# Expert outputs of a mixture-of-experts kernel: plain scatter with gated combine at the end, or scatter with addition of gated rows

## The chip, the cores and the metric

The kernel runs on one NeuronCore of one Trainium2 chip. The metric is device time in microseconds for one execution of the whole kernel. The core has a matmul engine (TensorE, in profiles PE, with its weight loads as PEld), a vector engine (VectorE, DVE), an activation engine (ScalarE, ACT), a general engine (GpSimd, POOL) and a queue engine that only issues transfers (SyncE, SP). Sixteen DMA engines move the data. Each engine works through its own instructions in program order. They meet only at semaphores, and a waiting instruction holds up everything behind it on its own engine.

## The reference

The model is one cross-attention layer followed by one mixture-of-experts feed-forward layer, on 4096 tokens of width 256 in float32. Of the attention only this matters here: it gives each token its new value `x`. The feed-forward layer is, in short:

```python
shared = silu(x_flat @ shared_w1.T) @ shared_w2.T            # hidden 1024
top_k_gates, top_k_idx = top_k(x_flat @ gate_w.T, 2)          # 2 of 8 experts for each token
top_k_gates = softmax(top_k_gates, axis=1)
expert_out[t, e] = silu(x_flat[t] @ experts_w1[e].T) @ experts_w2[e].T
selected[t] = sum over the token's two experts of gate * expert_out
x = x + shared + selected                                     # x_flat is layernorm(x)
```

So every token passes through the shared network and through two of eight experts. The two expert outputs are scaled by the gates and added to the token's row.

## The kernel before, in words

**Tiles.** The feed-forward work is cut into 52 tiles of 256 token rows, counted by `tau`. A shared tile takes 256 consecutive tokens, and there are 16 of them. A routed tile takes 256 "slots" that belong to one expert (32 pure tiles) or two half tiles of 128 slots of two experts (4 mixed tiles), 36 in all. `SH1 = 12` shared tiles come first (tau 0 to 11), then the 36 routed tiles (tau 12 to 47; `j = tau - SH1`), then 4 shared tiles (tau 48 to 51). While the first shared tiles run, the routing is worked out and the experts' weights are loaded, transposed and split in two float16 parts, 72 banks in all.

**Beats.** A tile has 4 beats, g = 0 to 3. In a beat TensorE does `up(tau, g)` (12 matmuls into a hidden bank, line 728), and then a `down` of two beats ago (12 matmuls, line 744): `down(tau - 1, 2)` at g = 0, `down(tau - 1, 3)` at g = 1, `down(tau, 0)` at g = 2 and `down(tau, 1)` at g = 3. ScalarE takes each hidden bank through two activations, and VectorE makes its low part (line 1416, or 1421 for a mixed tile). So the output of a tile is complete only within beat 1 of the next tile. There VectorE's `finish(tau - 1)` moves it out of its bank: `expert_rows` for a routed tile into one of two buffers `ybuf` (lines 1403 and 1406), `add_shared` for a shared tile straight into `xres`, the residual in SBUF (line 1392). The semaphore `y_done` tells of it, and `down(tau, 0)` waits for it, since there is a single output bank.

**Rows of a routed tile.** The normalised rows of all tokens lie in a DRAM tensor `ln_rows`. GpSimd's `gather_rows(j)` fetches the 256 rows of tile j by two indirect DMAs (line 506, one for each half h of 128 rows) into one of two buffers `xg`. SyncE's `rows_gathered(tau)` waits for both halves and transposes them by two DMAs (line 360) into one of two buffers `xT`. `up(tau, 0)` on TensorE waits for both transposes (`xt_in`).

**Expert outputs.** GpSimd's `scatter_outputs(j)` waits for `y_done` of tile j and writes its two halves by two indirect DMAs (line 513) to a DRAM tensor `expert_rows`. This has one row for each pair of token and choice, 8192 rows and some for empty slots. The order on GpSimd is written out: gather of tile j + 2 (both halves), then scatter of tile j (both halves). When the last routed tile is scattered, SyncE loads all of it back in 32 loads of 256 KB (line 390, eight buffers `grow`). `combine(i)` on VectorE multiplies the two rows of each token by its two gates and adds them to `xres`, two instructions for each of 32 groups of 128 tokens (line 1380), three groups a beat from beat 4 of the last shared tiles on. SyncE stores the result in 16 stores of 256 KB (line 398). The gates are worked out at beat 54, in the routed part.

**The table of slots.** While the shared tiles run, 64 small indirect DMAs of GpSimd (line 478) write each token's row number to its slot in a DRAM table `slot_rows`. The table is read back, turned by TensorE, and gives the rows to gather (`tok`) and the rows to scatter to (`yrow`).

## Time and profile before

| | us |
|---|---|
| median of 3 executions | 825.37 (823.55 to 827.49) |
| the profiled execution | 830.09 |
| its span, first to last instruction | 828.0 |

| engine | busy us | share of the span |
|---|---|---|
| PE | 734.7 | 89% |
| PEld | 647.8 | 78% |
| ACT | 437.8 | 53% |
| DVE | 391.8 | 47% |
| POOL | 278.4 | 34% |

The profiled execution took 2.1 us more than its span and 4.7 us more than the median. Busy shares are means over stages that differ. The attention and the first shared tiles take the first 377 us, the routed tiles lie between 377 and 768 us, and the last four shared tiles and the combine take the rest. A wait is written behind a row in square brackets, as the idle time before it and what ended that.

### The profile page before, as it was taken

What the parts mean: (1) busy time and instruction counts of PE and PEld (TensorE: products, weight loads), DVE (VectorE), ACT (ScalarE), POOL (GpSimd) and SP (SyncE); (2) the same over time, 40 slices, a digit from 0 to 9 for tenths busy, and PEclk for the clock granted to TensorE, in tenths of its full rate; (3) what the DMA queues carried; (4) which work ended last, traced back from release to release, by engine and by line L of the source; (5) the groups of instructions that cost most, each with busy time, mean ns of one, the idle gap of its engine ahead of it and who ended that gap; (6) DMA issues with size and microseconds to landing.
All of it is one profiled execution on the core that took longest, in us unless ns stands there. A gap on an engine that the chain in (4) does not pass through costs nothing.

```text
span 828.0 us, 17776 instructions
## 1 busy us (share of the span) xinstructions
PE 734.7 (89%) x6175; PEld 647.8 (78%) x6175; DVE 391.8 (47%) x914; ACT 437.8 (53%) x778; POOL 278.4 (34%) x338
## 2 busy tenths in 40 slices
PE   4989867984689979787999999999999999989976
PEld 3878757873478768676888888888888888877865
DVE  3456756765286354444333333333333333323497
ACT  2166645663276576654555555555555555555532
POOL 1000143353517555431444443444443333321100
PEclk9797988697889999989999999999999999999999
DMA  9302233220427767402222222223332222221396
GB/s 282 107 6 87 75 97 89 84 81 29 122 66 109 82 79 114 65 16 64 65 78 78 78 78 78 77 75 76 76 78 77 75 75 77 78 59 40 100 330 239
DMA packets 101353, 75.31 MB, mean 91 GB/s; under 512 B 63255, under 2 KB 93976, under 8 KB 101272
## 3 DMA queue, kind: packets, MB, share of 16 engines
q1 hardware_dynamic: 81816, 38.49, 19.7%
q10 hardware_dynamic: 10496, 16.78, 8.8%
q0 software_dynamic: 8960, 18.92, 7.6%
q8 instruction: 57, 0.93, 0.5%
q14 instruction: 24, 0.20, 0.1%
HBM read 42.62 MB, written 17.90 MB: 73 GB/s over the span
## 4 chain that ended last, share of the span: by engine, by line
PE 58%; issue 15%; DVE 9%; DMA 8%; POOL 6%; ACT 3%; POOLq 0%; SPq 0%; ACTq 0%; DVEq 0%
PE bank L744 25%; PE bank L728 25%; DMA stage<-in_L_ffn_experts_w_dram 3%; DMA rout<-in_L_ffn_experts_w_dram 3%; DVE xres L1380 3%; POOL wts L460 2%; POOL slot_rows L478 1%; PE bank L675 1%; POOL wts L465 1%; ACT wts L838 1%; PE bank L657 1%; PE bank L696 1%; DVE wts L1109 1%; ACT wts L925 1%; DVE work L1416 1%
## 5 line engine op out<-in xcount | busy, mean ns | idle before, releaser
L744 PE MATMUL bank<-wts,work 128*128 (+1 forms) x2496 | 316.0, 278 | 44.6 <-DVE xres L1392 26.0
L728 PE MATMUL bank<-work,wts 128*128 128x256 f16 (+1 forms) x2688 | 320.4, 269 | 11.2 <-DMA work<-stage 5.0
L744 PEld LDWEIGHTS bank<-wts,work 128*128 128x128 f16 x2496 | 245.5, 99 | 82.1 <-issue 30.5
L728 PEld LDWEIGHTS bank<-work,wts 128*128 (+1 forms) x2688 | 254.7, 99 | 45.5 <-issue 9.5
L984 ACT ACTIVATE work<-bank,tab 128x512 f32<-128x512 f32 (+1 forms) x224 | 145.1, 655 | 223.4 <-PE bank L728 219.8
L1416 DVE SCALAR_TENSOR_TENSOR work<-work,tab 128x512 f16<-128x512 f32 x192 | 143.7, 749 | 208.6 <-ACT work L989 208.0
L513 POOL DMA_INDIRECT expert_rows<-stage,yrow x72 | 78.8, 1094 | 234.5 <-DVE stage L1406 184.1
L989 ACT ACTIVATE work<-work,tab 128x512 f16<-128x512 f32 (+1 forms) x224 | 153.1, 690 | 6.8
L506 POOL DMA_INDIRECT stage<-ln_rows,tok x72 | 70.2, 976 | 35.5 <-issue 21.3
L925 ACT ACTIVATE wts<-bank,wscale 128x512 f16<-128x512 f32 x72 | 48.5, 679 | 57.4 <-DVE wscale L1095 37.0
L478 POOL DMA_INDIRECT slot_rows<-tokf,slot_u x64 | 65.6, 1025 | 29.6 <-issue 24.3
L1109 DVE SCALAR_TENSOR_TENSOR wts<-bank,wscale,wts 128x512 f16<-128x512 f32 x72 | 53.5, 748 | 19.8 <-ACT wts L925 19.1
L447 POOL PARTITION_ALL_REDUCE asq<-psq x18 | 7.2, 401 | 140.3 <-ACT wts L838 102.1
L1406 DVE TENSOR_SCALAR stage<-bank,tab 128x512 f32<-128x512 f32 x32 | 24.0, 750 | 53.8 <-PE bank L744 53.8
L675 PE MATMUL bank<-wts,work 77*128 77x266 f32 x128 | 39.9, 440 | 0.0
L460 POOL TENSOR_SCALAR wts<-xres,lgm,rstd 128x256 f32<-128x256 f32 x32 | 19.1, 596 | 43.2 <-issue 29.2
L1086 DVE TENSOR_TENSOR norm<-asq 128x1 f32<-128x1 f32 x18 | 2.8, 158 | 59.1 <-POOL asq L447 59.0
L666 PE MATMUL bank<-identf,work 128*77 128x128 f32 x64 | 14.5, 314 | 17.4 <-ACT work L908 17.4
L901 ACT ACTIVATE work<-work,negmax 128x154 f32<-128x154 f32 x32 | 13.4, 419 | 31.0 <-DVE negmax L1122 31.0
L657 PE MATMUL bank<-wts 128*128 128x154 f32 x128 | 27.9, 345 | 1.0 <-ACT wts L896 0.9
L1421 DVE SCALAR_TENSOR_TENSOR work<-work,tab 128x256 f16<-128x256 f32 x32 | 14.1, 482 | 30.3 <-ACT work L989 30.3
L675 PEld LDWEIGHTS bank<-wts,work 77*128 77x128 f32 x128 | 25.5, 222 | 3.2
(200 smaller groups left out, 567.2 us busy)
## 6 DMA issues: line engine op xcount, KB each, us to landing
stage<-in_L_ffn_experts_w_dram ACTq DMA_DIRECT2D x8, 1024.0 KB, 6.0
rout<-in_L_ffn_experts_w_dram ACTq DMA_DIRECT2D x8, 1024.0 KB
xres<-in_x_dram SPq DMA_DIRECT2D x4, 1024.0 KB, 11.0
ln_rows<-wts SPq DMA_DIRECT2D x32, 128.0 KB, 1.7
rout<-expert_rows SPq DMA_DIRECT2D x16, 256.0 KB, 4.7
stage<-expert_rows SPq DMA_DIRECT2D x16, 256.0 KB, 5.6
out_dram<-xres SPq DMA_DIRECT2D x16, 256.0 KB, 5.0
stage<-ln_rows,tok POOLq DMA_INDIRECT x72, 2.8
```

The source lines that it names most:

```text
L478: pool.indirect_dma_start(slot_dram, bass.IndirectOffsetOnAxis(slot_u[:, k, i:i + 1], 0), tokf[:, k, i:i + 1], None).then_inc(sm["scat"], 16)
L506: pool.indirect_dma_start(xg[:, j % 2, h, :], None, rows_dram, bass.IndirectOffsetOnAxis(tok[:, 2 * j + h:2 * j + h + 1], 0))\
L513: pool.indirect_dma_start(y_dram, bass.IndirectOffsetOnAxis(yrow[:, 2 * j + h:2 * j + h + 1], 0), ybuf[:, j % 2, h * D:(h + 1) * D], None) ...
L657: last = pe.matmul(pSC[i % 2][:, 0:C], xnT[:, i % 4, k, :], ktn[:, i // JT, k, :], start=(k == 0), stop=(k == 1))
L675: pe.matmul(q[:, 0:VW], pT[:, i % 2, r, :], vct[:, i // JT, r, :], start=(r == 0), stop=(r == 1))
L728: last = pe.matmul(pH[g][:, r * R + at:r * R + at + w], w1_part(part, sw, k, c * P, P), xT[tau % 2][:, sx, k, at:at + w], start=first, sto ...
L744: last = pe.matmul(pY[:, h * D:(h + 1) * D], hring[:, g, sh, r * R + h * P:r * R + (h + 1) * P], w2_part(off[h] if isinstance(off, tuple) ...
L925: act.activation(wflat[:, at:at + 512], q[:, :], ACT.Copy, scale=wscale[:, m, t:t + 1]).then_inc(sm["whi"], 1)
L984: halves(tau, lambda o_, i_, q, c: act.activation(o_, i_, ACT.Silu, scale=tab[:, q, c:c + 1]), sring[:, g % 2, :], pH[g][:, :], 0).then_in ...
L989: halves(tau, lambda o_, i_, q, c: act.activation(o_, i_, ACT.Copy, scale=tab[:, q, c:c + 1]), hring[:, g, 0, :], sring[:, g % 2, :], 1).t ...
L1109: dve.scalar_tensor_tensor(out=wflat[:, at + KD * HID:at + KD * HID + 512], in0=q[:, :], scalar=wscale[:, m, t:t + 1], in1=wflat[:, at:at ...
L1416: last = dve.scalar_tensor_tensor(out=hring[:, g, 1, :], in0=sring[:, g % 2, :], scalar=tab[:, 1, c:c + 1], in1=hring[:, g, 0, :], op0=ALU ...
```

## The change

The routed outputs are no longer stored one row for each choice and combined at the end. VectorE scales them by the gate when it moves them out of the bank, and GpSimd scatters them with addition into one row for each token in a DRAM tensor `expert_sums`.

- **Gate in the scale.** The table of slots carries two values a slot, token and gate (64 small DMAs as before, of 8 bytes a row). `turn_slots` turns two matrices and `slot_tokens` copies one more. The gates are worked out at beats 7 to 9, before the slots are scattered, and a half of a tile has 128 scales of its own. `expert_rows` therefore always takes two instructions of 256 columns, where a pure tile took one of 512.
- **Addition in DRAM.** `add_outputs(j, h)` on GpSimd writes one half by an indirect DMA with addition. Each one waits until the one before it has landed (`sum_st`), since two of them may touch the same row.
- **Order on GpSimd.** Gathers and additions alternate by halves: gather (j + 2, 0), add (j, 0), gather (j + 2, 1), add (j, 1). Before, they alternated by tiles.
- **Zeros.** `expert_sums` is filled with zeros by four 1 MB stores and a small one on SyncE's queue, during the attention.
- **The end.** SyncE loads the sums in 16 loads of 256 KB, and VectorE adds each with one instruction of 512 columns, two a beat. `SH1` is 13, so 13 shared tiles come first and 3 last.

```diff
-    SH1 = 12
+    SH1 = 13
...
-            for u in range(2):
-                sp.wait_ge(y_st[u], 32 * (ROUTED // 2))
-            for i in range(NT):
-                load_outputs(i)
...
+            sp.wait_ge(sm["sum_st"], 16 * HALVES)
+            for q in range(NT // 2):
+                load_sums(q)
+                if q == GROW - 1:
+                    next_rows(NF - 1)
+                if q >= GROW - 1:
+                    store_result(2 * (q - GROW + 1))
...
-            def gather_rows(j):
-                if j == 0:
+            def gather_rows(j, h):
+                if j == 0 and h == 0:
                     pool.wait_ge(sm["tok_ready"], 1)
-                    pool.wait_ge(sm["wt_ps"], 8 * NS - 4)
-                if j >= 2:
-                    pool.wait_ge(xt_in[j % 2], 32 * ((SH1 + j - 2) // 2 + 1))
+                    pool.wait_ge(sm["wt_ps"], 8 * NS)
+                tau = SH1 + j - 2
+                if j >= 2 and h == 0:
+                    pool.wait_ge(xt_in[tau % 2], 32 * (tau // 2 + 1))
+                pool.indirect_dma_start(xg[:, j % 2, h, :], None, rows_dram,
+                                        bass.IndirectOffsetOnAxis(tok[:, 2 * j + h:2 * j + h + 1], 0))\
+                    .then_inc(rows_in[j % 2], 16)
+
+            def add_outputs(j, h):
+
+                if h == 0:
+                    pool.wait_ge(sm["y_done"], SH1 + j + 1)
+                if j == 0 and h == 0:
+                    pool.wait_ge(sm["zero_st"], 16 * (B + 1))
+                if j + h > 0:
+                    pool.wait_ge(sm["sum_st"], 16 * (2 * j + h))
+                pool.indirect_dma_start(sum_dram, bass.IndirectOffsetOnAxis(yrow[:, 2 * j + h:2 * j + h + 1], 0),
+                                        ybuf[:, j % 2, h * D:(h + 1) * D], None, compute_op=ALU.add)\
+                    .then_inc(sm["sum_st"], 16)
...
-            gather_rows(0)
-            gather_rows(1)
-            for j in range(ROUTED):
-                if j + 2 < ROUTED:
-                    gather_rows(j + 2)
-                scatter_outputs(j)
+            for j in range(3):
+                for h in range(2):
+                    if j < 2:
+                        gather_rows(j, h)
+            for j in range(ROUTED):
                 for h in range(2):
+                    if j + 2 < ROUTED:
+                        gather_rows(j + 2, h)
+                    add_outputs(j, h)
...
+                if q == 2:
+                    link(dve.tensor_tensor(tab[:, q, 1:1 + HALVES], tab[:, q, 1:1 + HALVES], gate_rows, ALU.mult))
...
+            def combine(q):
+
+                dve.wait_ge(grow_in[q % GROW], 16 * (q // GROW + 1))
+                if added > q >= SH1:
+                    dve.wait_ge(sm["y_done"], ROUTED + q + 1)
+                two = xres[:, 2 * q:2 * q + 2, :]
+                dve.tensor_tensor(two, two, grow[q % GROW], ALU.add).then_inc(sm["comb_done"], 1)
...
                 if j >= 2:
-                    dve.wait_ge(y_st[j % 2], 32 * ((j - 2) // 2 + 1))
+                    dve.wait_ge(sm["sum_st"], 32 * (j - 1))
```

On GpSimd, at the start of the routed part, this stood in a row before: four gathers for tiles 0 and 1 (three of them in one row), then two gathers for tile 2, two scatters of tile 0, and so on.

```order
L506 DMA stage<-ln_rows,tok 128x512 [waits wt_ps,tok_ready]
L506 DMA stage<-ln_rows,tok 128x512 x3
L506 DMA stage<-ln_rows,tok 128x512 [waits xt_in0]
L506 DMA stage<-ln_rows,tok 128x512
L513 DMA expert_rows<-stage,yrow 17408x256 [waits y_done]
L513 DMA expert_rows<-stage,yrow 17408x256
L506 DMA stage<-ln_rows,tok 128x512 [waits xt_in1]
```

With the change the same place reads:

```order
L518 DMA stage<-ln_rows,tok 128x512 [waits wt_ps,tok_ready]
L518 DMA stage<-ln_rows,tok 128x512 x3
L518 DMA stage<-ln_rows,tok 128x512 [waits xt_in1]
L530 DMA expert_sums<-stage,yrow 4224x256 [waits zero_st,y_done]
L518 DMA stage<-ln_rows,tok 128x512
L530 DMA expert_sums<-stage,yrow 4224x256 [waits sum_st]
L518 DMA stage<-ln_rows,tok 128x512 [waits xt_in0]
L530 DMA expert_sums<-stage,yrow 4224x256 [waits sum_st,y_done]
```

The second gather of tile j + 2 has moved from in front of the wait for `y_done` of tile j to behind it and behind the first addition of tile j.

On VectorE, among the last shared tiles, the first two beats with a combine read so before (`rout` and `stage` hold the loaded rows, line 1392 is the output of a shared tile, line 1416 the low part of a hidden bank):

```order
L1380 SCALAR_TENSOR_TENSOR xres<-rout,gates,xres 128x256 [waits grow_in1]
L1380 SCALAR_TENSOR_TENSOR xres<-rout,gates,xres 128x256 [waits dchain]
L1380 SCALAR_TENSOR_TENSOR xres<-rout,gates,xres 128x256 [waits grow_in2]
L1380 SCALAR_TENSOR_TENSOR xres<-rout,gates,xres 128x256 [waits dchain]
L1392 SCALAR_TENSOR_TENSOR xres<-bank,tab,xres 128x512 [waits y_ps]
L1416 SCALAR_TENSOR_TENSOR work<-work,tab 128x512 [waits hi_done]
```

and so with the change:

```order
L1409 TENSOR_TENSOR xres<-xres,rout 128x512 [waits grow_in0]
L1409 TENSOR_TENSOR xres<-xres,rout 128x512 [waits grow_in1]
L1418 SCALAR_TENSOR_TENSOR xres<-bank,tab,xres 128x512 [waits y_ps]
L1439 SCALAR_TENSOR_TENSOR work<-work,tab 128x512 [waits hi_done]
L1409 TENSOR_TENSOR xres<-xres,rout 128x512 [waits grow_in2]
L1409 TENSOR_TENSOR xres<-xres,rout 128x512 [waits grow_in3]
```

A beat holds two instructions of combine where it held six.

## Rows read from the trace of the kernel before

**Rows 1.** Busy time by stretch: us, then each engine's, PEclk, DMA share, GB/s

```profile
205.00:377.00 172.00, 140.77 (x1163) 120.90 (x1163) 91.93 (x192) 101.43 (x161) 85.87 (x99) 0.93 0.51 82
377.20:379.70 2.50, 2.50 (x12) 1.77 (x13) 0.00 (x0) 0.00 (x0) 1.89 (x2) 0.50 0.51 113
609.20:619.68 10.48, 10.48 (x98) 9.39 (x96) 3.66 (x5) 5.64 (x9) 4.18 (x4) 1.00 0.39 77
800.00:818.00 18.00, 12.41 (x109) 10.78 (x110) 17.50 (x37) 5.64 (x8) 0.00 (x0) 0.97 1.10 375
```

**Rows 2.** Timeline of PE: start us, us, line, operation, count; two tile starts

```profile
609.20 1.47 PE L728 MATMUL bank<-work,wts 128*128 128x256 f16 x12
...
619.68 1.47 PE L728 MATMUL bank<-work,wts 128*128 128x256 f16 x12
```

**Rows 3.** Timeline of POOL: scatters, gather, and a scatter near the end

```profile
605.19 1.25 POOL L513 DMA_INDIRECT expert_rows<-stage,yrow  x1 [5.39 <-DVE stage L1406]
606.75 0.98 POOL L513 DMA_INDIRECT expert_rows<-stage,yrow  x1 [0.30 <-issue]
...
609.32 0.97 POOL L506 DMA_INDIRECT stage<-ln_rows,tok  x1 [0.30 <-issue]
...
774.76 1.22 POOL L513 DMA_INDIRECT expert_rows<-stage,yrow  x1 [9.35 <-DVE stage L1403]
```

**Rows 4.** Chain that ended last, in order of time: gather to first routed matmul

```profile
370.24 2.84 DMA stage<-ln_rows,tok
...
373.15 1.21 SPq L360
...
374.40 2.66 DMA work<-stage
...
377.19 2.74 PE bank L728 x12
```

**Rows 5.** Timeline of DVE: a tile's output leaves its bank, whole and in halves

```profile
614.64 0.75 DVE L1406 TENSOR_SCALAR stage<-bank,tab 128x512 f32<-128x512 f32 x1 [1.70 <-PE bank L744]
...
773.61 0.87 DVE L1403 TENSOR_SCALAR stage<-bank,tab 128x256 f32<-128x256 f32 x2 [1.70 <-PE bank L744]
```

**Rows 6.** Timeline of PE: the first matmuls of two mixed tiles

```profile
726.88 2.12 PE L728 MATMUL bank<-work,wts 128*128 128x128 f16 x24 [1.03 <-issue]
...
741.05 2.20 PE L728 MATMUL bank<-work,wts 128*128 128x128 f16 x24 [1.05 <-issue]
```

**Rows 7.** Timeline of DVE: the output of the mixed tile that started at 726.88

```profile
747.84 0.88 DVE L1403 TENSOR_SCALAR stage<-bank,tab 128x256 f32<-128x256 f32 x2 [1.86 <-PE bank L744]
```

**Rows 8.** Timeline of PE at and behind long waits, which stand in brackets

```profile
294.52 2.44 PE L744 MATMUL bank<-wts,work 128*128 128x256 f16 x12 [4.17 <-DVE xres L1392]
...
299.25 1.47 PE L744 MATMUL bank<-wts,work 128*128 128x256 f16 x12
...
353.75 2.72 PE L744 MATMUL bank<-wts,work 128*128 128x256 f16 x12 [4.24 <-DVE xres L1392]
...
359.68 1.49 PE L744 MATMUL bank<-wts,work 128*128 128x256 f16 x12
361.01 0.60 PE L696 MATMUL bank<-identf,rout 128*128 128x128 f32 x4
361.44 1.47 PE L728 MATMUL bank<-work,wts 128*128 128x256 f16 x12
...
381.26 1.47 PE L728 MATMUL bank<-work,wts 128*128 128x256 f16 x12
...
801.92 1.47 PE L744 MATMUL bank<-wts,work 128*128 128x256 f16 x12 [3.67 <-DVE xres L1392]
```

**Rows 9.** Line 506, the gathers: from issue to landing

```profile
DMA to landing us min/median/max: 2.6/2.8/4.8
```

**Rows 10.** Line 513, the scatters: from issue to landing

```profile
DMA to landing us min/median/max: 2.4/2.7/3.8
```

**Rows 11.** Waits from 620 us on: who waited for whom, us in total, times, longest

```profile
PE bank L744 <- DVE xres L1392: 9.6, 3, 3.7
```

More of the change, by code:

```diff
@@ L774, in turn_slots @@
                 pe.wait_ge(sm["slot_in"], 16)
-                pe.transpose(pRoute[:, 0:HALVES], slot_rows, identf[0:HALVES, 0:HALVES]).then_inc(sm["slot_ps"], 1)
+                for a in range(2):
+                    last = pe.transpose(pRoute[:, a * P:a * P + HALVES], slot_rows[:, a:2 * P:2], identf[0:HALVES, 0:HALVES])
+                last.then_inc(sm["slot_ps"], 1)
             def before_beat(n):
@@ L1390, in add_shared @@
                 dve.wait_ge(sm["y_ps"], BANKS * tau + BANKS)
+                if tau >= SH1 and combined > i // 2:
+                    dve.wait_ge(sm["comb_done"], i // 2 + 1)
                 two = xres[:, i:i + 2, :].rearrange("p a d -> p (a d)")
@@ L1398, in expert_rows @@
                 if j >= 2:
[L1399 removed]
+                    dve.wait_ge(sm["sum_st"], 32 * (j - 1))
                 c, to = column(tau), ybuf[:, j % 2, :]
[L1401 to L1406 removed]
+                for h in range(2):
+                    last = dve.tensor_scalar(to[:, h * D:(h + 1) * D], pY[:, h * D:(h + 1) * D],
+                                             tab[:, 2, c + h:c + h + 1], None, ALU.mult)
                 last.then_inc(sm["y_done"], 1)
@@ L1446, in _ @@
                     if n_ - BACK >= 4:
-                        for i in range(combined, min(combined + PER, NT)):
-                            combine(i)
-                        combined = min(combined + PER, NT)
+                        added = tau - ROUTED if g > 0 else tau - ROUTED - 1
+                        for q in range(combined, min(combined + 2, NT // 2)):
+                            combine(q)
+                        combined = min(combined + 2, NT // 2)
             finish(NF - 1)
-            dve.wait_ge(sm["y_done"], NF)
-            for i in range(combined, NT):
-                combine(i)
 _INS = ['x', 'ctx_1024', 'L0_xattn_Wk', 'L0_xattn_Wv', 'L0_xattn_bv', 'L0_xattn_Wq', 'L0_xattn_bq',
```

101 lines of the change are left out of this document (44 added, 57 removed).

## The prediction, made before the changed kernel ran

> **What bounds the kernel now.** I read the busy time by stretch first. In the routed part TensorE is busy for the whole of a tile, at a granted clock of 1.00, so that this part is bound by TensorE alone [rows 1]. A pure routed tile takes 619.68 - 609.20 = 10.48 us [rows 2], eight blocks of 12 matmuls at 1.31 us. Every other engine has time to spare there. What matters for a change of order is then by how much each input of TensorE is early. The timeline of GpSimd and the chain of waits tell that for the gathered rows. The second gather of a tile starts at 609.32, that is 0.12 us into a tile [rows 3], and it is for the tile that starts one tile later, at 619.68. What a second gather needs until TensorE can start is shown once without anything else in the way, at the first routed tile: the gather is issued at 370.24 and has landed 2.84 us later, the two transposes are issued from 373.15 on, the second lands 2.66 us after 374.40, and TensorE starts at 377.19 [rows 4]. That is 6.95 us from the start of the second gather to the first matmul. Before the change the gather is ready at 0.12 + 6.95 = 7.07 us of 10.48, early by 3.4 us.
>
> **The change where it matters: the second gather.** It now stands on GpSimd behind the wait for `y_done` of tile j and behind the first addition of tile j, and it is for tile j + 2. The output of tile j is complete only within tile j + 1. So the whole of the following has to fit in one tile, counted from the start of tile j + 1:
> - VectorE starts to move the output at 614.64 - 609.20 = 5.44 us [rows 2, 5].
> - It takes two instructions, now for pure tiles too: 0.87 us in place of 0.75 [rows 5].
> - GpSimd starts the addition 774.76 - 773.61 - 0.87 = 0.28 us later [rows 3, 5].
> - The next instruction of GpSimd, now the gather, starts 606.75 - 605.19 = 1.56 us after that [rows 3].
> - 6.95 us from there to the first matmul of tile j + 2 [rows 4].
>
> The sum is 15.10 us against 10.48, so TensorE waits 4.62 us at the start of each tile. The loop closes on itself: `up(tau, 0)` stands in front of the `down` blocks that complete the output of the tile before, so a late tile makes the next output late as well, and the wait is not made up. Tiles j = 2 to 35 have such a gather, 34 of them. 31 of the intervals follow on a pure tile: 31 x 4.62 = 143.2 us. Three follow on a mixed tile. There the output starts to move 747.84 - 741.05 = 6.79 us into the tile [rows 6, 7], the sum is 6.79 + 0.87 + 0.28 + 1.56 + 6.95 = 16.45 us, and the tile took 741.05 - 726.88 = 14.17 us before [rows 6]: 3 x 2.28 = 6.8 us.
>
> **The clock behind each wait.** The trace has waits of about this length. After 5.03 us without matmuls the granted clock is 0.50 from 377.20 to 379.70, the lower level of 1.2 GHz [rows 1], and the two blocks from 377.19 take until 381.26, 4.07 us in place of 2.62: 1.45 us lost [rows 4, 8]. A block of line 728 or 744 takes 1.31 us at full clock and the four transposes of line 696 take 361.44 - 361.01 = 0.43 us, so a block, the transposes and a block take 3.05 us. After the wait of 4.24 us they took 359.68 - 353.75 = 5.93 us, 2.88 lost, and after that of 4.17 us they took 299.25 - 294.52 = 4.73 us, 1.68 lost [rows 8]. After the wait of 3.67 us the first block took its full-clock 1.47 us and nothing was lost [rows 8]. The new waits are longer than 3.67 us, so I take about the mean of the three that lost, 1.9 us, and keep 0 and 2.9 as the ends. The slow blocks come right behind the wait and so in front of the output of the tile before, which needs the first four blocks. The loss therefore adds to the loop in full: 34 x 1.9 = 64.6 us. "TensorE: Matmul & The Clock Gate" in the Trainium skill, section "HAM oscillation", says that a kernel which waits for a transfer in every iteration starts every iteration at the low clock and pays again each time. The wait of 3.67 us without a loss speaks against "every"; with the mean of all four waits, 1.5 us, the term would be 51 and not 65 us.
>
> **The other parts.**
> - The addition itself has no row. Its nearest ones are the scatters, with 2.4 to 3.8 us to landing, and the gathers, with 2.6 to 4.8 [rows 9, 10]. An addition has to read the row that it writes, so below a scatter's cost nothing speaks for it, and above I let it hold up the gather queued behind it by up to 4.8 - 2.8 = 2.0 us, 34 x 2.0 = 68 us. I take 0: at the scatters' pace two additions in series need some 2 x 4 us, which a loop of 17 us hides. They would become the bound themselves only above 8 us each. "DMA: Bandwidth & Descriptors" in the Trainium skill, section "Anatomy of one DMA", fits such a transfer as 2.0 us and the bytes at 436 GB/s, for 128 KB 2.3 us. By that figure the gather leg would be 0.5 us shorter and 34 tiles would give back 17 us; the measured 2.84 goes before it.
> - The second eviction instruction (0.12 us) and the wait for the additions of tile j - 2 are in the loop or hidden by it. Were the gather in time, the 0.87 us would just fit.
> - Early gates, 8-byte slots, one more transpose, the zeros: the stretch from 205 to 377 us has TensorE busy for 140.8 of 172 us, so 31 us of gaps [rows 1]. A thirteenth shared tile there fills some of them, between nothing and its whole 10.48 us. The moved gate work and the 4 MB of zeros are in the same stretch or before it and take some of that back. I take a gain of 5 us, from 0 to 10.
> - The end. TensorE waited 9.6 us for VectorE's output of shared tiles [rows 11], which stood behind six combine instructions in a beat, and at 800 to 818 us VectorE was busy for 17.5 of 18 us with the DMA engines full [rows 1]. Two instructions of some 0.75 us (by the 512-column row in rows 5) leave room in a beat of 2.62 us, and the traffic falls from 48 to 32 transfers of 256 KB, 12.6 to 8.4 MB. In place of these waits the loads start later, since the last two additions run one after the other: by some 2.7 us, a scatter's landing [rows 10]. I take 9.6 - 2.7 = 7 us of gain, from 3 to 10.
>
> **Sum.** 143.2 + 6.8 + 64.6 - 5 - 7 = +202.6 us. Against the profiled execution of 830.1 us this gives 1032.7, and a span of 1030.6. The median of the runs shown is 825.4, 4.7 below that execution, so the forecast for the median is 1028.
>
> **Rivals.**
> - The waits come, but the clock does not fall, as at 801.92. Then 202.6 - 64.6 = +138 us, 963. For it: the one wait of 3.67 us. Against it: all three waits of 4.17 us and above. 1 in 10.
> - The addition is slow. It reads before it writes and nothing in this trace does so. The gather behind it waits as long as it is longer than the 1.3 us lead on the queue. At 2.0 us more the time is 1028 + 68 = 1096; above 8 us for each addition the two in series set the loop, and at 10 us the loop is 21 us and the time some 1028 + 34 x 4 = 1164. For it: twice the accesses to DRAM, 72 times. Against it: 0.39 of the DMA engines in use [rows 1], so bandwidth is there. 1 in 8 for over 1100.
> - The other side: the second gather is in time, and what is left is the gain at both ends, 825.4 - 12 = 813. Its place is the start of each routed tile, and it decides whether that gather can start before 10.48 - 6.95 = 3.53 us of the tile. For that the wait in front of it would have to end before 3.5 us, while the last matmuls of the awaited output run until about 5.4. The halved traffic and the freed VectorE speak for a gain at the end, but nothing there reaches the routed part. 3 in 100.
> - The change doesn't do what it says: the queue could order things so that the landing order hides the move. The printed order of GpSimd has the gather behind the wait, so this has no chance of its own.
>
> **How the numbers follow.** Forecast 1028, with a chance of three in four. Its own range: 16 us less if the clock costs 1.45 us a wait, 15 less if gathers land in 2.4 us and not 2.84, 12 less from larger gains at the ends, which gives 985; 34 more if the clock costs 2.9 and some of the 68 of the addition, which gives 1100. That range leaves out the fixed clock below and the slow addition above, about 2 in 10. Half a per cent is about what a measurement of this kernel can tell from no change. Faster by more than that 0.03, within it 0.01, slower 0.96.
>
> **What would show it.** In the profile of the changed kernel a pure routed tile takes 16 to 17.5 us from start to start. TensorE's first block of each tile waits about 4.6 us for the transposes (work<-stage), and the clock of the routed part is below 0.9. On GpSimd the second gather starts some 1.6 us after the first addition and about 8.2 us into the tile. VectorE is no longer waited for at the end. The prediction is wrong if tiles start every 10.5 us, if the addition lands later than 5 us after issue, or if the block behind the wait takes 1.5 us.

## The result and the profile after

| | before | with the change |
|---|---|---|
| median, us | 824.5 (823.55 to 827.49, 4 executions) | 1080.5 (1075.02 to 1085.62, 4 executions) |
| profiled execution, us | 830.1 | 1075.0 |
| its span, us | 828.0 | 1073.3 |
| mean granted clock of TensorE | 0.944 | 0.853 |

The ratio is 1.308, with an interval of 1.302 to 1.314. The kernel before ran again beside every experiment, with medians from 824.9 to 829.9 us, and each ratio below is taken against its own. Some executions fall in a slower state whatever the kernel (one of e3's, at 1059.1 us), and the ratios leave these out. The forecast was 1028 with a range of 985 to 1100. The sign, the place and the mechanism came out as forecast. The size of several terms did not, and one of them, the addition, had been put at nothing.

The page of the changed kernel shows it first. The line of the granted clock is high in the first third and then falls to 7 and 8 tenths. The costliest group, the first matmuls of a beat, was idle for 220.8 us in front of its work, 212.9 us of it for the transposed rows:

```profile
PEclk9988888699999888787878878788887878788799
...
L749 PE MATMUL bank<-work,wts 128*128 128x256 f16 (+1 forms) x2688 | 357.8, 291 | 220.8 <-DMA work<-stage 212.9
```

Busy time by stretch, with the columns of [rows 1]: the stretch ahead of the routed tiles, 100 us inside them, and the end.

```profile
205.00:360.00 155.00, 137.42 (x1225) 122.85 (x1223) 93.53 (x192) 110.27 (x171) 77.92 (x89) 0.96 0.47 91
560.00:660.00 100.00, 68.36 (x503) 54.77 (x504) 18.99 (x30) 29.42 (x42) 27.86 (x20) 0.79 0.23 40
1025.00:1073.00 48.00, 38.80 (x360) 33.99 (x358) 23.79 (x38) 20.40 (x32) 6.77 (x4) 0.99 0.70 198
```

In a routed tile TensorE was busy all the time at a clock of 1.00 before [rows 1]. Now it is busy for 68 of 100 us at 0.79, and no other engine reaches 30. So nothing is saturated: the routed part is bound by a loop of waits. The chain of waits that ended last shows one turn of it, from one tile's first matmul to the next's:

```profile
598.01 2.74 PE bank L749 x12
600.75 1.61 PE bank L765 x12
602.36 1.31 PE bank L749 x12
603.67 1.32 PE bank L765 x12
604.99 0.02 issue
605.02 0.89 DVE stage L1428 x2
605.90 0.27 issue
606.17 1.84 POOL expert_sums L530
608.01 0.30 issue
608.32 2.75 DMA stage<-ln_rows,tok
...
611.13 1.19 SPq L361
...
612.37 4.40 DMA work<-stage
616.77 0.13 issue
616.90 2.74 PE bank L749 x12
```

This is the loop of the prediction, link for link. The timeline of GpSimd over the same tile:

```profile
606.17 1.84 POOL L530 DMA_INDIRECT expert_sums<-stage,yrow  x1 [10.40 <-DVE stage L1428]
608.32 1.09 POOL L518 DMA_INDIRECT stage<-ln_rows,tok  x1 [0.30 <-issue]
610.49 1.60 POOL L530 DMA_INDIRECT expert_sums<-stage,yrow  x1 [1.08 <-DMA expert_sums<-stage,yrow]
612.39 0.98 POOL L518 DMA_INDIRECT stage<-ln_rows,tok  x1 [0.31 <-issue]
```

Behind the first addition stands the gather for the second half of the coming tile (608.32), and behind the second addition that for the first half of the tile after it (612.39), which is early. What an addition and a gather take to land, by their lines (the additions first, answering to [rows 10], then the gathers, [rows 9]):

```profile
L530 POOL DMA_INDIRECT expert_sums<-stage,yrow x72: 1552/1843/2102, 380.0 to 1040.2; - x72
...
DMA to landing us min/median/max: 3.7/4.1/5.7
```

```profile
L518 POOL DMA_INDIRECT stage<-ln_rows,tok x72: 945/984/1105, 352.2 to 1007.6; - x72
...
DMA to landing us min/median/max: 2.7/3.2/4.5
```

An addition keeps GpSimd for 1.84 us where a scatter kept it for 0.98 to 1.25 [rows 3], and lands after 4.1 us where a scatter took 2.7 [rows 10].

The spans split into three stages, cut at the first routed matmul and at the first matmul of the last shared tiles:

| us | before | after | difference | forecast |
|---|---|---|---|---|
| up to the first routed matmul | 377.2 | 360.3, with one tile more | -16.8, less a tile of 10.5: -27.3 | -5 |
| routed tiles | 391.0 | 668.9 | +277.9 | +214.6 |
| last shared tiles and combine | 59.8 | 44.0, with one tile less | -15.8, and a tile of 10.5: -5.3 | -7 |
| span | 828.0 | 1073.3 | +245.3 | +202.6 |

Of the 277.9 us, 207.8 are 34 waits at the starts of tiles 2 to 35, 6.11 us each in the mean. The remaining 70.1 us, 2.1 a tile, are slower matmuls. All of this comes from one execution of each kernel. That of before took 5.6 us more than its median, and that of the changed kernel 5.5 us less than its own, so that the medians lie 11 us further apart (256.0 us) than these two executions (244.9). This will matter for the first row.

So the experiments had three questions: whether the place of the gather is the whole cause, why the wait is 6.1 us in the mean and not the forecast 150.0 / 34 = 4.4, and where the 22 us more at the front come from.

### The profile page after: what moved, and what is told of

Same layout as the page of the kernel before. It is cut to its first block, busy times and chain, and to the rows that moved or that the text cites. A ratio compares the mean times of both kernels' runs of the same rounds, so it can differ in the third digit from the quotient of the medians.

```text
span 1073.3 us, 17790 instructions
## 1 busy us (share of the span) xinstructions
PE 788.8 (73%) x6176; PEld 669.5 (62%) x6176; DVE 381.3 (36%) x900; ACT 438.5 (41%) x778; POOL 332.1 (31%) x340
## 4 chain that ended last, share of the span: by engine, by line
PE 41%; DMA 23%; issue 12%; POOL 10%; DVE 7%; SPq 4%; ACT 2%; POOLq 0%; ACTq 0%; DVEq 0%
PE bank L749 18%; PE bank L765 16%; DMA work<-stage 12%; DMA stage<-ln_rows,tok 10%; POOL expert_sums L530 6%; SPq L361 4%; DVE stage L1428 3%; POOL wts L471 2%; PE bank L717 1%; POOL wts L476 1%; POOL slot_rows L489 1%; PE bank L696 1%; POOL wts L478 1%; ACT wts L861 1%; PE bank L611 1%
## 5 line engine op out<-in xcount | busy, mean ns | idle before, releaser
L749 PE MATMUL bank<-work,wts 128*128 128x256 f16 (+1 forms) x2688 | 357.8, 291 | 220.8 <-DMA work<-stage 212.9
L749 PEld LDWEIGHTS bank<-work,wts 128*128 (+1 forms) x2688 | 271.3, 107 | 276.4 <-issue 222.7
L765 PE MATMUL bank<-wts,work 128*128 (+1 forms) x2496 | 339.8, 291 | 29.8 <-DVE xres L1418 26.9
L765 PEld LDWEIGHTS bank<-wts,work 128*128 128x128 f16 x2496 | 258.1, 105 | 79.7 <-issue 28.1
L530 POOL DMA_INDIRECT expert_sums<-stage,yrow x72 | 128.7, 1787 | 462.7 <-DVE stage L1428 416.8
L518 POOL DMA_INDIRECT stage<-ln_rows,tok x72 | 73.9, 1027 | 42.4 <-issue 21.3
L1428 DVE TENSOR_SCALAR stage<-bank,tab 128x256 f32<-128x256 f32 x72 | 31.5, 479 | 88.6 <-PE bank L765 88.6
L458 POOL PARTITION_ALL_REDUCE asq<-psq x18 | 7.1, 392 | 108.6 <-ACT wts L861 70.1
L471 POOL TENSOR_SCALAR wts<-xres,lgm,rstd 128x256 f32<-128x256 f32 x32 | 18.9, 589 | 41.3 <-issue 41.3
L478 POOL TENSOR_TENSOR wts<-wts 128x256 f16<-128x256 f32 x32 | 22.5, 703 | 2.7
## 6 DMA issues: line engine op xcount, KB each, us to landing
out_dram<-xres SPq DMA_DIRECT2D x16, 256.0 KB, 5.1
rout<-expert_sums SPq DMA_DIRECT2D x8, 256.0 KB, 4.3
stage<-expert_sums SPq DMA_DIRECT2D x8, 256.0 KB, 5.5
```

The lines of the kernel that those rows point to most:

```text
L518: pool.indirect_dma_start(xg[:, j % 2, h, :], None, rows_dram, bass.IndirectOffsetOnAxis(tok[:, 2 * j + h:2 * j + h + 1], 0))\
L530: pool.indirect_dma_start(sum_dram, bass.IndirectOffsetOnAxis(yrow[:, 2 * j + h:2 * j + h + 1], 0), ybuf[:, j % 2, h * D:(h + 1) * D], Non ...
L749: last = pe.matmul(pH[g][:, r * R + at:r * R + at + w], w1_part(part, sw, k, c * P, P), xT[tau % 2][:, sx, k, at:at + w], start=first, sto ...
L765: last = pe.matmul(pY[:, h * D:(h + 1) * D], hring[:, g, sh, r * R + h * P:r * R + (h + 1) * P], w2_part(off[h] if isinstance(off, tuple) ...
L1428: last = dve.tensor_scalar(to[:, h * D:(h + 1) * D], pY[:, h * D:(h + 1) * D], tab[:, 2, c + h:c + h + 1], None, ALU.mult)
```

## Experiments on the place of the gathers

**By tiles again (e1).** Both gathers of tile j + 2 stand ahead of both additions of tile j, as before the change.

```diff
             for j in range(ROUTED):
                 for h in range(2):
                     if j + 2 < ROUTED:
                         gather_rows(j + 2, h)
+                for h in range(2):
                     add_outputs(j, h)
```

> The changed kernel with one thing undone: on GpSimd both gathers of tile j + 2 stand again in front of the wait for the output of tile j, and both additions behind it. Theory (the second gather behind the output is what costs the time): TensorE's waits of 6.1 us at the start of routed tiles go, and with them the lost clock. The routed part falls back from 669 to some 391 us. What the first and the last part gained stays, 17 us at the start of the first routed tile and 16 us behind the last. The time is 825 - 33 = about 792 us, up to 800 if the second gather, which now follows two additions in series (3.6 us into the next tile in place of 0.1), is sometimes late. Rival (the additions themselves hold up TensorE, through the queue or the eviction in two instructions): the time stays above 900 us.

Measured: 837.9 us (830.78 to 843.11) beside 829.9, ratio 1.013 (1.004 to 1.023). 243 us are gone, so the place of the second gather was their cause. But I had expected 792 to 800. 23 tiles still wait, 24.4 us in all, and the routed part takes 420.5 us where it took 391.0. GpSimd's timeline has the reason:

```profile
601.59 1.88 POOL L530 DMA_INDIRECT expert_sums<-stage,yrow  x1 [2.01 <-DVE stage L1428]
606.82 1.59 POOL L530 DMA_INDIRECT expert_sums<-stage,yrow  x1 [3.35 <-DMA expert_sums<-stage,yrow]
608.72 1.00 POOL L518 DMA_INDIRECT stage<-ln_rows,tok  x1 [0.30 <-issue]
610.03 0.98 POOL L518 DMA_INDIRECT stage<-ln_rows,tok  x1 [0.30 <-issue]
```

The second addition waits for the first to land, 5.2 us from start to start, and both gathers are queued behind it. The end of the pair, shortly before 608.7, is then what sets the gathers, not the wait for `xT`. The wait in series that I had called hidden by the loop was hidden only as long as the loop was slow.

**Three tiles ahead (e2).** The gathers of tile j + 3 stand between the two additions of tile j. There GpSimd would only wait for the first addition.

```diff
             for j in range(3):
                 for h in range(2):
-                    if j < 2:
-                        gather_rows(j, h)
+                    gather_rows(j, h)
             for j in range(ROUTED):
+                add_outputs(j, 0)
                 for h in range(2):
-                    if j + 2 < ROUTED:
-                        gather_rows(j + 2, h)
-                    add_outputs(j, h)
+                    if j + 3 < ROUTED:
+                        gather_rows(j + 3, h)
+                add_outputs(j, 1)
```

> The changed kernel with the gathers three tiles ahead: add (j, 0), gather (j + 3, 0), gather (j + 3, 1), add (j, 1). The gathers then fill the time in which the second addition waits for the first to land. Theory: as with the order by tiles, 792 us, and 0 to 5 us less than that order, since the second gather starts about 10 us into a tile and not 3.6 us into the next. Rival (the additions themselves are the cost): above 900 us.

Measured: 803.3 us (800.75 to 804.49), ratio 0.970 (0.964 to 0.976), some 11 above the 792 that I expected. Of these, 6.7 are the front of the profiled execution (first routed matmul at 367.0, where the changed kernel had 360.3). The rest is within what two rounds differ by: the 792 was reckoned from 825, and the kernel before took 829.9 beside this run. Timeline of GpSimd, one tile:

```profile
563.98 1.84 POOL L530 DMA_INDIRECT expert_sums<-stage,yrow  x1 [3.98 <-DVE stage L1428]
566.13 1.11 POOL L518 DMA_INDIRECT stage<-ln_rows,tok  x1 [0.30 <-issue]
567.55 0.98 POOL L518 DMA_INDIRECT stage<-ln_rows,tok  x1 [0.30 <-issue]
568.83 1.67 POOL L530 DMA_INDIRECT expert_sums<-stage,yrow  x1 [0.30 <-issue]
```

The second addition starts 0.30 us behind the gathers and no longer waits for the first. Over the whole run it still waits for it in 5 of 36 tiles, 13.1 us in all; the last three tiles have no gather to put between. Busy time by stretch over 100 us of routed tiles:

```profile
560.00:660.00 100.00, 100.00 (x916) 88.62 (x914) 36.40 (x58) 53.79 (x77) 51.61 (x37) 1.00 0.44 76
```

TensorE is never idle there. The routed part takes 391.6 us, as before the change (391.0). So with the gathers early the additions cost the routed part nothing, and the whole change is a gain of 3%. What made it a loss of 31% is the order on one queue.

## An experiment on the clock

**Filler matmuls (e3).** 36 matmuls whose result nobody reads stand on TensorE ahead of the first block of tiles 2 to 35, where it would be idle.

```diff
+                    if g == 0 and SH1 + 2 <= tau < SH1 + ROUTED:
+                        for _ in range(36):
+                            pe.matmul(ps[5][:, 0:R], w1_part(0, 0, 0, 0, P), w1_part(0, 0, 1, 0, R),
+                                      start=True, stop=True)
```

> The changed kernel with 36 matmuls of no use in front of the first block of the routed tiles 2 to 35, into a bank that nobody reads. They take 3.9 us and fall into the wait of 6.1 us, so TensorE stands still for 2.2 us only. Theory (the blocks behind the wait are slow because the clock fell during it): the granted clock of the routed part goes from 0.82 to near 1.00, the four blocks behind the wait take 5.2 us in place of 7.4, and the time falls by 34 x 2.2 = 75 us to about 1005 us. Rival (the slow blocks come from something else, such as operands that arrive late): the blocks stay at 7.4 us and the time stays at 1080 us.

Measured: 1038.5 us (1031.08 to 1059.11), 42 less than the changed kernel, ratio 1.254 (1.245 to 1.263). Timeline of TensorE, where the filler is line 834:

```profile
599.96 2.74 PE L749 MATMUL bank<-work,wts 128*128 128x256 f16 x12 [3.25 <-DMA work<-stage]
...
612.01 4.09 PE L834 MATMUL bank<-wts 128*128 128x256 f16 x36
618.17 1.48 PE L749 MATMUL bank<-work,wts 128*128 128x256 f16 x12 [2.07 <-DMA work<-stage]
...
635.12 1.48 PE L749 MATMUL bank<-work,wts 128*128 128x256 f16 x12 [2.34 <-DMA work<-stage]
```

Work was added and the time fell. Where the clock holds, the first block takes 1.48 us instead of 2.74, and a tile takes 635.12 - 618.17 = 16.95 us instead of 18.9. The filler and the wait behind it (4.09 + 2.07 = 6.16 us) are about as long as the wait was, so what changed is the clock: its mean in the routed part is 0.97 here and 0.81 in the changed kernel. In numbers of the whole routed part: 628.4 us, less 391.0 for the work, 34 x 4.09 = 139.1 for the filler and 81.9 of waits, leaves 16.4 us of slower matmuls, where the changed kernel has 70.1. That is 54 us less for the clock, of which filler and waits (221.0 us against 207.8) take back 13. I had expected 1005. Ten of the 30 pure tiles with a filler still lose the clock, as at 599.96 behind a wait of 3.25 us. The shortest wait that lost it was 2.14 us, while others of up to 2.83 us kept it, so the filler was too short to show the term alone.

## Experiments on the price of an addition

**A plain write in its place (e4).** The same DMAs in the same order without the addition. The sums are then not computed.

```diff
-                                        ybuf[:, j % 2, h * D:(h + 1) * D], None, compute_op=ALU.add)\
+                                        ybuf[:, j % 2, h * D:(h + 1) * D], None)\
```

> The changed kernel with its order and its waits, but the indirect DMAs write and don't add, so the sum of two experts' outputs is left out and one of the two remains. It prices the addition itself. Theory (the addition reads and writes, and its traffic slows the transposes beside it): the issue falls from 1.85 to 1.25 us, the second transpose lands 2.7 us after its issue in place of 4.1, the wait falls from 6.1 to 4.1 to 4.6 us, and the time falls by 34 x 1.5 to 34 x 2.0, to 1013 to 1030 us. Rival (any second DMA beside the transposes slows them): only the 0.6 us of the issue goes, and the time is about 1060 us.

Measured: 1011.0 us (1007.41 to 1013.23), ratio 1.220 (1.213 to 1.227), 70 less than with the addition. The mean wait is 4.46 us. The same part of the chain as above:

```profile
607.24 1.24 POOL expert_sums L530
...
608.79 2.69 DMA stage<-ln_rows,tok
...
612.78 2.69 DMA work<-stage
...
615.60 2.74 PE bank L749 x12
```

Every link is now the one that the rows of before gave: 1.55 us from the write to the gather (forecast 1.56), 6.81 us from there to the matmul (6.95). A pure tile takes 17.07 us in the median, where the forecast had 15.10 + 1.9 = 17.0. In the routed part of the profiled executions the addition is worth 668.9 - 605.0 = 63.9 us: 56.1 of waits and 7.8 of slower matmuls. The clock fell in all 34 tiles, the shortest wait being 3.17 us.

**One addition of two (e9).** The second addition of each tile is left out, and half of the sums with it; the counts that `sum_st` is awaited for are halved to match. The first stays on the chain, but nothing adds beside the transposes.

```diff
                 for h in range(2):
                     if j + 2 < ROUTED:
                         gather_rows(j + 2, h)
-                    add_outputs(j, h)
+                    if h == 0:
+                        add_outputs(j, h)
```

> The changed kernel with the second addition of each routed tile left out, so half of the expert outputs is missing. The first addition, its place and its issue time stay, and so does the gather behind it. Theory (the second addition, which starts just before the transposes of the gathered rows, slows them): the second transpose lands 2.7 us after its issue in place of 3.6 to 4.4, the wait at a routed tile is 5.1 us in place of 6.1, and the time falls by 34 x 1.0 to 34 x 1.4 us, to 1033 to 1046 us. Rival (the first addition slows them, or the transposes are slow by themselves in this order): 1075 to 1085 us.

Measured: 1019.7 us (1017.68 to 1023.88), ratio 1.236 (1.229 to 1.243), a mean wait of 4.99 us. Its chain:

```profile
602.97 1.88 POOL expert_sums L530
...
605.16 2.87 DMA stage<-ln_rows,tok
...
609.33 2.54 DMA work<-stage
...
611.99 2.74 PE bank L750 x12
```

The addition's longer issue is there (2.19 us to the gather), while the transposes take 2.54 us again and not 4.40. That 4.40 is from one of the slowest tiles. Over all such links of the chain the transposes take 3.64 us in the median in the changed kernel (2.53 to 4.41), 2.62 with plain writes (2.51 to 3.35) and 2.53 here (2.49 to 2.56). So the 1.65 us by which the wait is longer than with plain writes have two parts. About 0.5 us (4.99 - 4.46) is the longer issue of the first addition. About 1.1 us (6.11 - 4.99) comes from the second addition, which is under way while the rows are transposed, and the transposes are longer by as much. A plain write in its place costs them 0.1 us in the median, so it is the addition that slows them and not any second DMA. The time came out 13 us below the range that I had given, since the clock cost less too: 616.9 - 391.0 - 169.6 = 56.3 us in place of 70.1.

## Experiments on the stretch ahead of the routed tiles

**Thirteen shared tiles alone (e5)**, in the kernel before, with the waits that the new order of outputs and combine needs.

```diff
-    SH1 = 12
+    SH1 = 13
```

> The kernel before with only one thing of the change: 13 shared tiles come first and 3 last (scatter and gated combine as before, now four groups of tokens in a beat). Theory (the gain ahead of the first routed tile comes from the thirteenth tile, which fills gaps of TensorE beside the weight work and spreads that work over four more beats): the first routed tile starts at about 365 us in place of 377 although one tile more lies before it. The end gets longer by about 5 us against its four tiles less one, since VectorE has 29 us of combine in 8 beats. The time is 824 - 22 + 5 = about 808 to 815 us. Rival (the gain ahead comes from the moved gate work or the other edits): the first routed tile starts at 377 + 10 - 5 us or later, and the time is 824 to 832 us.

Measured: 829.0 us (823.75 to 833.62) beside 828.7, ratio 0.999 (0.995 to 1.003). I had expected 365 for the first routed matmul and 808 to 815 us. It comes at 383.4, 6 us later than before. By this one execution the tile of 10.5 us would have filled 4 us of gaps, but e12 below, which is as fast as the kernel before, has the first routed matmul at 368.5 and not at 377.2. Against the mean of these two the tile costs its whole length, so nothing shows that it fills gaps. At the end VectorE, with its combine crowded into three tiles, is waited for by 6.1 us at once.

**Three tiles ahead with twelve (e6), and with the old spacing of the weight banks (e7).** Both start from e2.

```diff
-    SH1 = 13
+    SH1 = 12
```

```diff
-            return [EARLY + k for k in range(late) if LATE0 + k * (BANKS * SH1 - 4) // late == n]
+            return [EARLY + k for k in range(late) if LATE0 + k * (BANKS * SH1 - 8) // late == n]
```

> The kernel with gathers three tiles ahead (803 us), with 12 shared tiles first and 4 last, as before the change. Theory (the thirteenth tile makes the gain ahead): the first routed tile starts again at about 377 us in place of 367, and the end takes about 52 us in place of 44. The time is about 803 + 10 + 8 = 821 us. Rival (the other edits make it): the first routed tile starts at 367 - 10 = 357 us, and the time is about 801 us.

> The kernel with gathers three tiles ahead (803 us), 13 shared tiles first, but the 48 late weight banks in 44 beats as before and not in 48. It parts the thirteenth tile's two effects. If the wider spacing is what helps, the first routed tile starts some 5 to 10 us later than 367 us and the time is 808 to 813 us. If it is the matmul work of the tile that fills gaps anyway, the time stays at 803 us within 3 us.

Measured: 810.6 us (ratio 0.978, 0.971 to 0.984) for twelve tiles, between my 821 and the rival's 801, and 807.8 us (0.976, 0.970 to 0.983) for the old spacing. With twelve tiles the first routed matmul comes at 359.9, against 377.2 before, and with the old spacing at 366.1, against 367.0 in e2. So neither the tile nor the spacing is the cause. What is left are the edits of the table of slots and of the gates.

**Eight-byte slots (e10, and e11 with thirteen tiles) and early gates (e12)**, each alone in the kernel before. The idea came from ScalarE's waits from 240 to 355 us: it waits for the experts' weights while the 64 small writes of the table run, 11.2 us in the kernel before, 19.5 in e5 and nothing in the changed kernel. e10 and e11 also read the table back into another buffer, behind two more waits of SyncE, as the changed kernel does. That buffer was not tested without the wider slots.

```diff
-        slot_dram = nc.dram_tensor("slot_rows", [HALVES * P, 1], F32, kind="Internal").ap()
+        slot_dram = nc.dram_tensor("slot_rows", [HALVES * P, 2], F32, kind="Internal").ap()
...
-                                        tokf[:, k, i:i + 1], None).then_inc(sm["scat"], 16)
+                                        tokf[:, k, i, :], None).then_inc(sm["scat"], 16)
```

```diff
-                if n == SPLIT + 2:
+                if n == 7:
                     gate_difference()
+                if n == 9:
+                    gate_weights()
```

> The kernel before with one part of the change: a slot of the table has 8 bytes instead of 4 (the second value is a zero that nothing reads), and the table is read back into another buffer. Open is what makes the routed part start at 357 to 367 us in kernels with the change and at 377 to 383 us in those without. In the traces without the change ScalarE waits for the experts' weights while the small scatters run (19.5 us in all in the kernel before with thirteen tiles, 11.2 in the kernel before, 0 in the changed one), and a load of 1 MB issued at 291.05 is not there before 310.55. Theory A: the 4-byte writes hold up the weight loads on the DMA engines. Then the weights land within 13 us, the wait of ScalarE is below 4 us, the first routed matmul comes at 360 to 366 us and the whole takes 812 (808 to 818). Rival B, the early gates, or rival C, the execution: the wait stays and the time is 824 to 831.

> The kernel before with thirteen shared tiles ahead and 8-byte slots. Theory A (4-byte writes hold up the weight loads): the routed part starts at 362 to 370 us with a tile more ahead, against 383 with 4-byte slots, and the whole takes 808 to 815, the thirteenth tile being worth some 3 us more. Rivals B and C: 826 to 832 as with 4-byte slots.

> The kernel before with the gates worked out at beats 7 to 9 instead of 12 and 50 to 54, and nothing else. Theory A (4-byte writes hold up the weight loads): 824 to 830, no difference, and ScalarE still waits about 11 us for the weights. Rival B (the early gates give VectorE room later): 812, the first routed matmul at 360 to 366 us.

Measured, beside 825.2 us:
- e10: 808.5 us (805.78 to 811.56), ratio 0.981 (0.976 to 0.986)
- e11: 814.6 us (811.97 to 820.05), ratio 0.987 (0.982 to 0.991)
- e12: 823.5 us (819.8 to 829.89), ratio 1.001 (0.997 to 1.005)

The wider slot is worth 17 us, the early gates nothing. The view of DMA by queue, from 200 to 360 us, has the weight loads on queue 10 and SyncE's transfers on queue 1 (packets, MB, share of the 16 engines). The kernel before, then e12, then e10:

```profile
q10 hardware_dynamic: 5520, 9.44, 30.8%
q1 hardware_dynamic: 12032, 3.67, 18.2%
```

```profile
q10 hardware_dynamic: 5520, 9.44, 31.5%
q1 hardware_dynamic: 11972, 3.58, 19.0%
```

```profile
q10 hardware_dynamic: 5520, 9.44, 22.9%
q1 hardware_dynamic: 14148, 4.14, 15.4%
```

In this pair the same packets and bytes of queue 10 hold the engines for 31% of the time beside writes of 4 bytes, and for 23% beside writes of 8. Queue 10 alone does not tell all kernels apart: with thirteen tiles it is 25.9% in e5 (4 bytes) and 25.5% in e11 (8 bytes). The two queues together do: 49.0, 50.5 and 48.7% in the kernel before, e12 and e5, and 38.3 and 41.9% in e10 and e11. The stretch from 240 to 340 us, kernel before and then e10, shows what follows:

```profile
240.00:340.00 100.00, 89.06 (x783) 78.02 (x782) 55.97 (x114) 71.43 (x115) 59.18 (x62) 0.98 0.69 100
```

```profile
240.00:340.00 100.00, 96.55 (x881) 87.11 (x880) 60.03 (x117) 79.51 (x126) 67.51 (x71) 1.00 0.50 94
```

TensorE is busy for 7.5 us more out of 100, with the DMA engines busy for 50 us where they were for 69. The first routed matmul comes at 352.8, earlier than the 360 to 366 of my expectation. ScalarE waits 1.6 us for weights in e10 and 12.0 in e12. With thirteen tiles e11 has the first routed matmul at 371.8, outside the expected 362 to 370, and a wait of 7.4 us, where e5 had 383.4 and 19.5. "DMA: Bandwidth & Descriptors" in the Trainium skill, section "Specifications", says that below 512 bytes the engine reads, modifies and writes. Both widths are below that, and the two runs still differ by 17 us. No run here shows a read behind these writes, nor why the engines are held longer beside the narrower ones; that the width acts through the DMA engines is argued from the shares and ScalarE's waits. e11 has a tile more ahead and is 6 us slower than e10, as e5 was no faster than the kernel before: a thirteenth tile pays only where the combine is light, in e2 against e6, by 7 us. These two ran in different rounds, and their ratios (0.964 to 0.976 and 0.971 to 0.984) overlap a little.

## The version that beats both

**Turning the table earlier (e8).** From e2, the table of slots is turned three beats earlier, and the first gather waits for four weight banks less.

```diff
-        TURN = BANKS * SH1 - 3
+        TURN = BANKS * SH1 - 6
...
-                    pool.wait_ge(sm["wt_ps"], 8 * NS)
+                    pool.wait_ge(sm["wt_ps"], 8 * NS - 4)
```

> The kernel with gathers three tiles ahead (803 us), with the table of slots turned three beats earlier, and the first gather waiting for the first matrices of the weights only, as before the change. The last slots are scattered 17 us before GpSimd gets the table, so the data is there. Theory: TensorE's wait of 4.9 us at the first routed tile goes, and with it 1.5 us of lost clock: 797 us. Rival (SyncE's queue or the weight banks hold the first gathers anyway): no change, 803 us.

Measured: 797.4 us (794.75 to 806.5), ratio 0.961 (0.954 to 0.967), 4% faster than the kernel before. The time is the forecast one, and TensorE's wait at the first routed tile is gone from the trace. But the profiled execution was the slowest of the four (806.5 us): there the shared tiles end later, and the first routed matmul comes at 369.4, not earlier than in e2. So the trace doesn't show the gain itself, and e2's 803.3, from another round, has a ratio interval that overlaps this one.

## Why the prediction was right, and where it was not

- **The place and the loop: right.** The gather behind the wait and the addition, five links to the first matmul, a loop that closes on itself. The chain shows them in that order, and e2, with only the gathers moved, brings the routed part back to 391.6 us.
- **"I take 0" for the addition: wrong, and the largest miss.** The step that failed is the price of the addition on the chain. It rested on the loop of 17 us hiding two additions in series, which is right for their landing. But an addition holds GpSimd for 1.84 us and not 1.25, and the second one runs beside the transposes, which take 3.64 us in the median, up to 4.41, and not 2.66. The 34 waits together are 207.8 us and not 150.0, 58 us more, which is 6.11 us for 4.41 in the mean. The prediction had this as an upper bound of 2.0 us a tile. The measured 1.7 us lie nearer to that bound than to the value taken. e4, without the addition, has the mean wait of the forecast: 4.46 us.
- **The mixed tiles: too small.** Behind the 31 pure tiles the wait is 6.18 us for 4.62, behind the three mixed ones 5.39 for 2.28. The 14.17 us that the prediction took for a mixed tile hold 1.05 us of idle time [rows 6], which is now part of the wait, and the first mixed tile took 12.88 us before and not 14.17. Three such idle times move 3 us from the clock's term to the waits.
- **The clock: right in kind, a little small in size.** All 35 waits from 4.6 to 6.75 us lost it. 70.1 us were lost and 64.6 forecast. The mean of the three losses that the prediction lists is 2.0 us and not 1.9, which would have given 68. "TensorE: Matmul & The Clock Gate" in the Trainium skill, section "HAM oscillation", has such a loop pay in every iteration. The trace agrees for waits of 4.6 us and more, e4's for its shortest of 3.17, and the mean that I had held against it, 51 us, was the worse figure.
- **The front: wrong in cause and size.** The forecast was 5 us for a thirteenth tile that fills gaps. The two executions differ by 27 us. e5 shows no gain from the tile. e10 shows 17 us for the wider slots, an edit that I had counted among those that "take some of that back". The trace of before already had the sign: ScalarE's waits for weights, which I did not read because they were not on the chain at the routed tiles. The other 10 of the 27 us are no more than single executions scatter: with 4-byte slots and twelve tiles the first routed matmul comes at 377.2 and 368.5 (e12), and with 8-byte slots and thirteen tiles anywhere from 357.6 to 371.8. The 11 us by which the medians lie further apart than the two executions point the same way.
- **The end: right.** 5.3 us of gain for 7, and the change still has one wait of 3.31 us for a shared tile's output there, where the prediction said none.
- **The time.** The misses have both signs. 57.8 for the waits, 5.5 for the clock, -22.3 for the front and 1.7 at the end make 42.7 us more span than forecast. The median is 52.5 above the forecast, since I had taken it 4.7 below the profiled execution and it is 5.5 above. That the range held it owes something to the front, where a gain came that the prediction had no reason for. Without the 22.3 us of the trace the median would be some 1103, above the range; with the 17 us of e10's medians in place of 27, some 1093, near its end.
- **The signs.** "What would show it" was only in part right. A pure tile takes 18.9 us from start to start and not 16 to 17.5. The second gather starts 2.15 us behind the first addition and not 1.6, and 10.3 us into the tile and not 8.2. There the prediction left out the lost clock that it had itself put ahead of the output. Of the 72 additions 7 landed later than 5 us after their issue (the last at 5.7), which it had named as a sign of being wrong.
- **The range.** Its lower end doesn't follow from its own terms. The gathers' shortest landing is 2.6 us [rows 9]; 2.4 is a scatter's [rows 10]. The upper bounds of the gains at the ends, 10 and 10, are 8 us above the 12 taken and not 12. With both put right the end would be near 996.
- **The rivals.** "The clock doesn't fall" is out by all 35 waits. "A slow addition" was half true: slower by 0.6 us to issue and 1.4 to land, and never near the 8 us at which it would set the loop. "The second gather is in time" has no case in the routed part. The gain that it would have left was put at 12 us; once the gathers are in time (e2) it is 27.

## What to carry to other kernels

When a wait is put into a queue, list what stands behind it there and ask when each of these must be ready. Here gathers moved by a few lines are the difference between 1080 and 803 us with the same work. A loop that has slack hides things that come back once the slack is used, as e1 shows. A price taken at nothing for an operation that no trace shows should be taken inside its bounds, and its effect on the transfers that run beside it belongs to it. Small writes may cost others more than themselves: look at who waits for the DMA engines while they run. And a stage's time from one execution holds that execution's scatter, here some 9 us at the front: set it beside the medians before giving it a cause.

## What the runs showed of the hardware that I had not expected

- An indirect DMA with addition (128 rows of 1 KB) held GpSimd for 1.84 us and landed after 4.1 us in the median. As a plain write it held it for 1.03 us in e4 and took 2.7 us to land.
- A second addition beside the two transposing DMAs of the gathered rows slowed the second of these from 2.53 us in the median (e9) to 3.64, and to 4.41 at most. A plain write in its place left 2.62 (e4).
- 64 indirect writes of 128 rows with 8 bytes a row in place of 4 (and another buffer for reading them back) made the kernel 2% faster. The transfers of the two hardware queues held the DMA engines for 38% of the time beside them in place of 49% (e10 and the kernel before), and for 42% in place of 49% with thirteen tiles (e11 and e5).
- Useless matmuls in front of a wait made the kernel 42 us faster. The trace puts 54 us to the clock, of which longer waits took back 13. Waits of 2.14 to 2.83 us behind them lost the clock in some tiles and kept it in others.
